# The router of 15 batches computed on GpSimd, ScalarE and VectorE in place of TensorE

**Trace summary.** The page is one execution under the profiler, slowest core; times in us unless marked ns, Lnnn a source line. Parts: engine busy times, 40 slices in busy tenths (PEclk is TensorE's granted clock), DMA queues, the critical chain, the costliest instruction groups (busy, mean ns, idle before and its releaser), DMA issues.

```text
span 1329.1 us, 23172 instructions
## 1 busy us (share of the span) xinstructions
PE 1278.9 (96%) x8071; PEld 753.7 (57%) x8071; DVE 1036.5 (78%) x1539; ACT 838.6 (63%) x1491; POOL 244.5 (18%) x199
## 2 busy tenths in 40 slices
PE   4899999999999999999999999898999999999997
PEld 3434344444443444444444444346899999999997
DVE  5878888888889888888888988854956656656665
ACT  2278888787787887877878778776333333333331
POOL 0000102112021021120211211213422222222221
PEclk8699999999999999999999999999999999999999
DMA  6866758758677677586766776722121211221120
GB/s 192 149 120 129 159 106 183 156 114 192 138 150 154 120 184 158 116 184 129 167 146 123 175 151 121 197 63 86 39 93 48 83 59 47 73 69 47 59 83 32
DMA packets 119060, 159.30 MB, mean 120 GB/s; under 512 B 20488, under 2 KB 64920, under 8 KB 118936
## 3 DMA queue, kind: packets, MB, share of 16 engines
q1 hardware_dynamic: 118976, 158.22, 52.2%
HBM read 97.34 MB, written 50.99 MB: 112 GB/s over the span
## 4 chain that ended last, share of the span: by engine, by line
PE 83%; DVE 13%; ACT 2%; DMA 1%; issue 1%; SPq 1%; POOL 0%; POOLq 0%; DVEq 0%; ACTq 0%
PE ps_exp L616 16%; PE ps_pv L626 16%; PE ps_max L806 13%; PE ps_max L829 13%; DVE mx L1026 7%; PE ps_max L645 6%; PE ps_side L602 4%; PE ps_side L674 3%; PE ps_side L603 2%; PE ps_side L604 2%; PE ps_side L676 2%; PE ps_side L675 2%; DVE xt_lo L1083 1%; PE ps_pv L787 1%; PE ps_exp L772 1%; PE ps_side L709 1%
## 5 line engine op out<-in xcount | busy, mean ns | idle before, releaser
L1026 DVE TENSOR_REDUCE mx<-ps_max 128x2 f32<-128x1024 f32 x512 | 616.9, 1218 | 70.8 <-PE ps_max L645 68.7
L874 ACT ACTIVATE probs<-ps_exp 128x512 f32<-128x512 f32 x1024 | 555.0, 594 | 163.5 <-PE ps_exp L616 160.7
L616 PE MATMUL ps_exp<-qs,ks 52*128 52x512 f32 x1024 | 384.7, 453 | 6.3 <-ACT probs L874 5.9
L645 PE MATMUL ps_max<-ks,qs 50*128 50x512 f32 x1024 | 373.1, 460 | 11.0 <-DVE mx L1026 5.8
L616 PEld LDWEIGHTS ps_exp<-qs,ks 52*128 52x128 f32 x1024 | 158.9, 185 | 297.8 <-ACT probs L874 263.4
L626 PE MATMUL ps_pv<-probs,vals 128*32 128x512 f32 x2048 | 273.6, 606 | 1.1 <-ACT probs L874 1.1
L991 ACT ACTIVATE act_out<-ps_max,b 128x512 f32<-128x512 f32 x128 | 87.9, 689 | 175.6 <-PE ps_max L806 173.4
L829 PE MATMUL ps_max<-w,h_hi 128*128 128x256 f32 x1024 | 191.6, 286 | 0.4 <-DVE h_lo L1223 0.3
L806 PE MATMUL ps_max<-xt_hi,w 128*128 128x512 f32 x512 | 182.3, 401 | 2.6 <-DVE xt_lo L1203 2.6
L829 PEld LDWEIGHTS ps_max<-w,h_hi 128*128 128x128 f32 x1024 | 161.1, 190 | 4.4 <-issue 0.5
L645 PEld LDWEIGHTS ps_max<-ks,qs 50*128 50x128 f32 x1024 | 148.9, 190 | 21.4 <-DVE mx L1026 14.3
(11 more groups left out here) (138 smaller groups left out, 1467.2 us busy)
## 6 DMA issues: line engine op xcount, KB each, us to landing
qs<-q_parts_dram SPq DMA_DIRECT2D x186, 128.0 KB, 4.4
ks<-k_parts_dram SPq DMA_DIRECT2D x186, 128.0 KB, 4.4
q_parts_dram<-q_parts SPq DMA_DIRECT2D x64, 256.0 KB, 5.4
k_parts_dram<-k_parts SPq DMA_DIRECT2D x64, 256.0 KB, 3.0
rows_to_turn<-attn_out SPq DMA_DIRECT2D x18, 512.0 KB, 4.7
xt<-in_inputs_turned SPq DMA_DIRECT2D x16, 512.0 KB, 6.3
ctx_rows<-ctx_t SPq DMA_DIRECT2D x256, 32.0 KB
inv_wide<-inv_dram SPq DMA_DIRECT2D x32, 256.0 KB
```

What stands on the lines that cost most here:

```text
L616: nc.tensor.matmul(ps_exp[u % 2][:], ks[e][low:low + ROWS_EXP, c, kt * P:(kt + 1) * P], qs[e][low:low + ROWS_EXP, c, :], start=True, stop= ...
L645: last = nc.tensor.matmul(ps_max[n % 2][:, odd, :], qs[e][low:low + ROWS_MAX, c, qt * P:(qt + 1) * P], ks[e][low:low + ROWS_MAX, c, :], st ...
L874: nc.scalar.activation(probs[:, u % 8, :], ps_exp[u % 2][:], ACT.Exp).then_inc(exp_done, 1)
L1026: nc.vector.tensor_reduce(mx[:, c // 4, qt, :].rearrange("p (o c) -> p o c", o=2)[:, :, c % 4:c % 4 + 1], ps_max[n % 2][:], AX_X, ALU.max) ...
```

**Timings so far.**

- median of 3 runs: 1329.36 us (1328.62 to 1331.53)
- profiled execution: 1330.95 us, span 1329.1 us
- TensorE busy: 1278.9 us, 96%
- VectorE busy: 1036.5 us, 78%
- ScalarE busy: 838.6 us, 63%
- GpSimd busy: 244.5 us, 18%

**Computes.**

```python
# x: 16 batches of 512 rows of 256; 16 heads of 16
x = layernorm(x + attention(x))            # softmax(q k / 4 + alibi bias) v, then Wo
probs = softmax(x @ Wr.T)                  # the router: 8 experts, Wr is 8 x 256
h = gelu(x @ W1[7] + b1[7], approximate=False)       # 256 -> 1024
y = (h @ W2[7] + b2[7]) * probs[:, 7:8]    # 1024 -> 256, only the last expert is used
out = layernorm(x + y)
```

**Modification.** The first batch keeps its router on TensorE. For the other 15 GpSimd multiplies the rows with each of six experts' weights, broadcast to all partitions, and ScalarE sums each product with four copies that use its accumulator output. VectorE multiplies and sums the last two experts. Two buffers hold GpSimd's products. The load of later rows waits until the products have read theirs.

```diff
+BY_POOL = 6
+PRODUCTS_AHEAD = {0: 2, 2: 2, 4: 2, 6: 0}
+SUMS_BEHIND = {-1: (0,), 0: (1,), 1: (2,), 2: (3,), 3: (4,), 4: (5,)}
+BY_DVE_BEHIND = {0: BY_POOL, 2: BY_POOL + 1}
...
+        wide_pool = over("router_wide0", [P, BY_POOL, DIM], "w_lo")
+        wide_dve = over("router_wide1", [P, EXPERTS - BY_POOL, DIM], "w_hi")
+        prod = [over("router_products0", [P, TILES, DIM], "w_hi_rest"), over("router_products1", [P, TILES, DIM], "ctx_t")]
+        prod_dve = over("router_products2", [P, TILES, DIM], "inv_wide")
...
 # SyncE, slot of the feed-forward part
-
-                    sync.wait_ge(t_full, count(s * CH + CH))
-                    sync.dma_start(y_turn[1 - e][:], y_view[count(s + 3) % BATCH]).then_inc(y_turn_in[1 - e], 16)
...
                     f_store(s - 1)
+                if has_n:
+
+                    sync.wait_ge(t_full, count(s * CH + CH))
+                    sync.wait_ge(r_prod, count(s * BY_POOL + BY_POOL))
+                    sync.wait_ge(r_dve, count(s * 4 + 3))
+                    sync.dma_start(y_turn[1 - e][:], y_view[count(s + 3) % BATCH]).then_inc(y_turn_in[1 - e], 16)
...
 # TensorE, slot
                         first_product(s + 1, i)
-                        if i % 2 == 0 and not begin:
-                            router(s + 1, i // 2)
...
 # ScalarE
+            def sums_of(s, i):
+
+                for x in SUMS_BEHIND.get(i, ()):
+                    act.wait_ge(r_prod, count(s * BY_POOL + x + 1))
+                    for k in range(TILES):
+                        last = nc.scalar.activation(prod[x % 2][:, k, :], prod[x % 2][:, k, :], ACT.Copy, accum_out=logits[:, k, x:x + 1])
+                    last.then_inc(r_sum, 1)
...
                         nc.scalar.activation(yt_hi[:, c], ps_t[c][:], ACT.Copy).then_inc(t_high, 1)
+                    sums_of(s, -1)
...
+                    if not begin:
+                        sums_of(s, i)
...
 # VectorE, behind h_hi and h_lo of chunk i
+                    if has_n and not begin and i in BY_DVE_BEHIND:
+                        x = BY_DVE_BEHIND[i]
+                        j = x - BY_POOL
...
+                        wait(dve, r_dve, s * 4 + 2 * j)
+                        nc.vector.tensor_tensor(prod_dve[:], y_turn[1 - e][:],
+                                                wide_dve[:, j:j + 1, :].to_broadcast([P, TILES, DIM]), ALU.mult).then_inc(r_dve, 1)
+                        dve.wait_ge(r_dve, count(s * 4 + 2 * j + 1))
+                        nc.vector.tensor_reduce(logits[:, :, x:x + 1], prod_dve[:], AX_X, ALU.add).then_inc(r_dve, 1)
                     if has_n and i == HC - 1:
...
+                        else:
+                            dve.wait_ge(r_sum, count(s * BY_POOL + BY_POOL))
+                            dve.wait_ge(r_dve, count(s * 4 + 4))
+                            dve.sem_inc(r_step)
...
 # GpSimd, slot
                     for i in range(0, HC, 2):
+                        for _ in range(0 if isinstance(s, int) and s < 0 else PRODUCTS_AHEAD[i]):
+                            if x == 0:
+                                if isinstance(s, int) and s == 0:
+                                    pool.wait_ge(wide_in, 16 * 2)
+                                pool.wait_ge(y_turn_in[1 - e], count(n * 8 + (16 - 8 * (1 - e))))
+                            wait(pool, r_sum, s * BY_POOL + x - 1)
+                            nc.gpsimd.tensor_tensor(prod[x % 2][:], y_turn[1 - e][:],
+                                                    wide_pool[:, x:x + 1, :].to_broadcast([P, TILES, DIM]), ALU.mult).then_inc(r_prod, 1)
+                            x += 1
```

More of the change, by code:

```diff
@@ L208, in layers @@
         ffn = sb("ffn", [P, TILES, DIM])
+        offsets["w_hi_rest"] = offsets["w_hi"] + CH * DIM * 4
+        wide_pool = over("router_wide0", [P, BY_POOL, DIM], "w_lo")
+        wide_dve = over("router_wide1", [P, EXPERTS - BY_POOL, DIM], "w_hi")
+        prod = [over("router_products0", [P, TILES, DIM], "w_hi_rest"), over("router_products1", [P, TILES, DIM], "ctx_t")]
+        prod_dve = over("router_products2", [P, TILES, DIM], "inv_wide")
         wr_raw = sb("wr_raw", [EXPERTS, DIM])
@@ L249, in layers @@
         r_exp = sem("r_exp")
+        wide_in = sem("wide_in")
+        r_prod = sem("r_prod")
+        r_sum = sem("r_sum")
+        r_dve = sem("r_dve")
         f1_full = sem("f1_full")
@@ L544, in slot @@
                     load_first_rows()
+                if s == LAST:
+                    sync.wait_ge(side_full, used(s - 1, "v", 1))
+                    sync.dma_start(wide_pool.rearrange("p x d -> p (x d)"),
+                                   io["L0_ffn_Wr"][0:BY_POOL].rearrange("x d -> (x d)").partition_broadcast(P)).then_inc(wide_in, 16)
+                    sync.dma_start(wide_dve.rearrange("p x d -> p (x d)"),
+                                   io["L0_ffn_Wr"][BY_POOL:EXPERTS].rearrange("x d -> (x d)").partition_broadcast(P)).then_inc(wide_in, 16)
             sync.wait_ge(rows_in, 16)
@@ L777, in router @@
                 if t == 0:
[L778 to L782, removed]
+                    pe.wait_ge(ctx_kept, BATCH * GROUPS)
                 ts = slice(t * P, (t + 1) * P)
@@ L1244, in f_slot @@
                         means(1, BATCH - 1)
-                    if has_n and i == HC - 1:
-                        dve.wait_ge(r_full, count(n + 1))
-                        nc.vector.tensor_reduce(logits[:].rearrange("p t (x a) -> p t x a", a=1), ps_r.rearrange("p t k x -> p t x k"), AX_X,
-                                                ALU.add).then_inc(r_step, 1)
+                    if has_n and not begin and i in BY_DVE_BEHIND:
+                        x = BY_DVE_BEHIND[i]
+                        j = x - BY_POOL
+                        if first and i == 0:
+                            dve.wait_ge(wide_in, 16 * 2)
+                            dve.wait_ge(ctx_scaled, BATCH)
+                        wait(dve, r_dve, s * 4 + 2 * j)
[3 more added lines that the diff above has]
+                        nc.vector.tensor_reduce(logits[:, :, x:x + 1], prod_dve[:], AX_X, ALU.add).then_inc(r_dve, 1)
+                    if has_n and i == HC - 1:
+                        if begin:
+                            dve.wait_ge(r_full, 1)
+                            nc.vector.tensor_reduce(logits[:].rearrange("p t (x a) -> p t x a", a=1), ps_r.rearrange("p t k x -> p t x k"), AX_X,
+                                                    ALU.add).then_inc(r_step, 1)
+                        else:
+                            dve.wait_ge(r_sum, count(s * BY_POOL + BY_POOL))
+                            dve.wait_ge(r_dve, count(s * 4 + 4))
+                            dve.sem_inc(r_step)
                         dve.wait_ge(r_step, count(n * 6 + 1))
@@ L1311, in f_slot @@
                 n = s + 1
+                x = 0
                 if has_n:
                     for i in range(0, HC, 2):
+                        for _ in range(0 if isinstance(s, int) and s < 0 else PRODUCTS_AHEAD[i]):
[7 more added lines that the diff above has]
+                            x += 1
                         pool.wait_ge(h_high, count(n * HC + i + 1))
```

**After the run.** Run time went up by 12.6%.

| | before | after |
|---|---|---|
| median | 1328.99 us (4 runs) | 1497.63 us (1496.27 to 1498.41, 4 runs) |
| ratio | | 1.126, 95% interval 1.1246 to 1.1273 |
| profiled span | 1329.1 us | 1495.2 us |
| TensorE busy | 1278.9 us, 96% | 1313.8 us, 88% |
| VectorE busy | 1036.5 us, 78% | 1301.2 us, 87% |

The account below looks back on a forecast made before the run. A batch was bounded by GpSimd's products, then ScalarE's sums and Gelu and TensorE's last products, 29.2 us. To the 1328.99 us before it added 62 us over 15 batches and 9 us of holding: 1400 us, range 1362 to 1436.

Parts of the forecast that it names:

- What the router cost on TensorE: Router calls on TensorE: 0.36 us each, four in each of 15 batches, give back about 22 us without new waits.
- That the products and sums stand ahead of the Gelus: Feed-forward batches: Gelus wait behind GpSimd's products and ScalarE's sums; 29.2 us a batch, 4.1 more, 62 us over 15.
- The step that failed: Feed-forward batches: VectorE's additional product may hold GpSimd up; about 0.6 us a batch, 9 us in all.
- The rival: Feed-forward batches: every sum fits ScalarE's gaps and the 22 us are kept, 1307 us; chance of faster 0.09.

**Why the direction was right and the time wrong.**

**The main cause.** GpSimd's products hold up VectorE. Beside a product of 1024 elements on GpSimd (2.45 us), VectorE's casts, normalisations and subtractions of two inputs in SBUF were not done before the product was: a cast of 0.43 us took 2.63 us, and ended 0.25 us behind it. Over a batch these three kinds take 13.9 us longer than before, some 12 us of it beside products and 1.9 us beside GpSimd's subtractions, and with the two experts of 4.9 us VectorE is busy for 93% of the stage (475.69 of 510 us). With the products kept, but written where no engine reads them and ScalarE doesn't wait for them, the kernel took 1497.94 us, the same as the change's 1497.63 us. With rows of waits in place of the products, about as long and waited for in the same way, VectorE's casts took 0.44 to 0.45 us again, and the kernel 1432.51 and 1450.43 us. So it is the running of the products, and not the waiting for them, that sets the time.

The Trainium skill, "SBUF — State Buffer", section "Who interferes with whom", says that GpSimd and some of VectorE's instructions, such as casts and those with two inputs in SBUF, share a pair of ports: "Whoever issues first gets the shared pair for the whole instruction; the other fully blocks". The trace agrees: 2.63 us for a cast that was issued 0.06 us behind the start of a product.

**What the router cost on TensorE** was put at 22 us, from 0.36 us for each of 60 calls. With the router of the 15 batches taken off and nothing in its place the kernel took 1303.04 us beside 1331.32 us: 28 us. The step was right, its size a little small. The sum of 1400 us was built up from a batch without these calls, so this step is not what made it miss.

**That the products and sums stand ahead of the Gelus** was put at 4.1 us a batch, 29.2 us for the whole batch. This mechanism is there: with a row of waits in place of each product, which are met already and hold nothing up, a batch took 29.6 us (64 waits, two rows 3.9 us) and 31.2 us (72 waits, two rows 4.3 to 5.2 us; two products take 4.9), leaving aside that six of 14 batches paid 3 to 4 us more, put down to the long rows of waits. That is a second limit, under the first: with the products in place a batch takes 36.1 us. With the products in place and VectorE's two experts left out this limit lay at 34.2 us a batch; casts took 0.63 us on average there, as products still held some of them up.

**The step that failed** is the last term of the sum, "about 0.6 us a batch" for one engine holding the other up. It looked only at VectorE's additional product holding GpSimd up. The larger part is the other direction: six products of 2.45 us stand beside some 8 us of casts, subtractions and normalisations on VectorE, and both run in every batch. The row with the answer was at hand, a cast of 0.43 us with a longest of 1.84 us. In the trace before it is one of these two casts, 2.17 us together, beside a GpSimd sum of 1024 elements that ended at 935.57 us, where the last attention work meets the feed-forward part:

```profile
932.99 2.58 POOL L1275 TENSOR_TENSOR x_res<-x_res,bo 128x1024 f32<-128x1024 f32 x1
934.02 2.17 DVE L1220 CAST h_hi<-act_out 128x512 fp32r<-128x512 f32 x2
```

So the row taken for VectorE holding GpSimd up showed GpSimd holding VectorE up. From 960 us on the longest cast before was 0.61 us; the prediction priced a rare event, while the change takes GpSimd from 18% to 33% of the span. Measured, the term is 13.9 us of VectorE's time a batch. VectorE had 15.3 us of work a batch (183.85 us in 300 us, 12 batches), and 15.3 + 4.9 + 13.9 = 34 us are nearly the 36.1 us that a batch takes. The path failed with the term: the sum ran over GpSimd, ScalarE and TensorE, and VectorE, which sets the time, was not on it.

**The two experts on VectorE** weigh less than their 4.9 us a batch. Without them the kernel took 1472.4 us, 25 us less and not 15 x 4.9 = 74: the second limit, Gelus that wait for products, then leaves VectorE waiting, busy for 227 of 300 us. Only with ScalarE's waits for the products gone too did the time fall further, to 1443.56 us. VectorE was again full then (279 of 300 us), though its two experts were gone.

**The rival**, that every sum fits ScalarE's gaps and the 22 us are kept, did not come even with products out of the way: with short rows of waits in their place (0.7 to 1.0 us each), which hold nothing up, the kernel took 1348.08 us, still over before. How that splits between the sums, the rows and VectorE's two experts is not shown.

What stays open is how the 36.1 us split between the two limits where they meet. Holding without ScalarE's waits gives 1497.94 us, and waits without products some 1408 to 1430 us (estimated from the runs of 64 and 72 waits, 1432.51 and 1450.43 us, less the longer batches), so they aren't to be added.

**What to carry to other kernels.**

An engine that is idle in the profile isn't free: before elementwise work goes to GpSimd, add its time to that of VectorE's casts, scalings and two-input instructions in the same stage, as if they were on one engine, and compare the sum with the stage's limit. Here it is 6 x 2.45 + 4 x 1.29 = 19.9 us of GpSimd and about 12 us of such work on VectorE (8 casts, 4 subtractions, 4 normalisations, 4 additions of the gated rows, 2 products), 32 us, against 25 us a batch. As an estimate it is a low one: a batch took 36.1 us, and without VectorE's two experts and ScalarE's waits 32.1 us against a sum of 29.6. VectorE's full busy time misleads in the same way, as the held time counts as busy: of 34 us a batch some 20 are its own work. And work that feeds off a slow engine shouldn't stand in program order ahead of the instruction that frees the full engine's buffers.

**What was not expected of the hardware.**

- The same product of 1024 elements takes 2.45 us on GpSimd and 1.22 us on VectorE. The Trainium skill, "GPSIMD Engine Reference", section "4.1 Engine selection", puts GpSimd at about twice VectorE's time for two inputs; the trace agrees.
- Holding goes both ways: after the change GpSimd's subtraction of 1.29 us took up to 2.2 us behind a product of VectorE (1126.50 to 1128.71 us, beside VectorE's product of 1126.34 to 1127.56).
- A sum by ScalarE's accumulator is two instructions, a copy of 0.40 us and a read of the accumulator of 0.19 us, but they overlap: one sum follows another every 0.40 us.
- TensorE lost clock behind its gaps: after the change it stood for 3.43 us until 1133.44 us, and from 1134.5 to 1137.5 us its granted clock was 0.50, the lower level (1.2 GHz), where it was 1.00 from 1118 to 1130 us. The granted clock of the stage fell from 1.00 to 0.91. From 1000 to 1250 us no piece of the chain that ended last (the work followed back from the last instruction) is TensorE's, so this isn't what sets the time.
